# One-hot rows stored as bytes and loaded eight groups ahead, the groups' broadcast loaded two blocks ahead, in five graph convolutions

### What does this kernel compute?

```python
# typed (r0, r1); W: 8 x 16 x 16
x_src = x[src]
for r in range(8):
    msg = msg + jnp.where((edge_type == r)[:, None], x_src @ W[r], 0)
agg = jax.ops.segment_sum(msg * norm[:, None], dst, num_segments=6250)
# edge-conditioned (c0, c1, c2); ew: 8 x 256, eb: 256
W = (edge_attr @ ew + eb).reshape(E, 16, 16)
msg = jnp.einsum('ei,eio->eo', x[src], W)
agg = jax.ops.segment_sum(msg, dst, num_segments=6250)
```

### Which lines change?

The one-hot rows are stored in DRAM and kept in SBUF as bytes (U8) and no longer as bf16, in eight buffers of one group each and no longer four; their loads are issued eight groups ahead. `ra` gets four buffers, and both halves are loaded two blocks ahead, at the head of a loop step. `chain_keep_row` moves into the memory of `blockdiag`.

```diff
-        hots_d = dram("one_hot_rows_of_sources", (NBC * HG // 2, 128, 2, KT, 512), BF16)
+        hots_d = dram("one_hot_rows_of_sources", (NBC * HG // 2, 128, 2, KT, 512), U8)
...
-        cc_row = sb("chain_keep_row", [128, CH])
...
+        cc_row = blockdiag[:, :, :].rearrange("p g o -> p (g o)")
...
-        h_ra, h_rb = pair("h_ra"), pair("h_rb")
+        h_ra, h_rb = [sem(f"h_ra{k}") for k in range(4)], pair("h_rb")
...
-        h_ld = [Since(x) for x in l_st]
+        h_ld = [Since(x) for x in l_st + l_ms]
...
                 for k in range(4):
-                    hb.append(sb(f"{name}hb{k}", [128, 2 if make else 1, KT, 512], BF16, early))
+                    ra.append(sb(f"{name}ra{k}", [128, 2048], I16, early))
+                for k in range(4):
+                    hb.append(sb(f"{name}hb{k}", [128, 2, KT, 512], U8, early))
...
             def load_high(b, half):
-                if due(n := groups(b.on(-1), 4 * half + 4)):
+                if due(n := groups(b.on(-2), 4 * half + 4)):
                     SP.wait_ge(*h_mk.at(n))
                     SP.nop(nofuse=True)
                 for h in TWO:
                     of = pick_a[h, some(b, NG + 16 * half, 16), :].rearrange("(a t) c -> a (t c)", a=1)
-                    SP.dma_start(ra[half][64 * h:64 * h + 64, :], of.to_broadcast([64, 2048])).then_inc(h_ra[half].sem, 16)
+                    SP.dma_start(ra[2 * b.k + half][64 * h:64 * h + 64, :], of.to_broadcast([64, 2048]))\
+                        .then_inc(h_ra[2 * b.k + half].sem, 16)
...
                     if more:
+                        load_high(b.on(2), 0)
+                        load_high(b.on(2), 1)
                         load_ix(b.on(2))
                         load_low(b.on(2), 0)
                     if b.on(-1).exists():
                         store_sums(b.on(-1))
                     if more:
                         load_co(b.on(2))
-                        load_high(b.on(2), 0)
                         load_low(b.on(2), 1)
-                        load_high(b.on(2), 1)
...
-                if due(n := groups(b, q - 3)):
+                if due(n := groups(b, q - HG + 1)):
                     S.wait_ge(*h_cv.at(n))
-                S.dma_start(hb[q % 4][:, 0, :, :], stored_rows(b, q)).then_inc(h_ld[q % 4].sem, 16)
+                S.dma_start(hb[q // 2][:, q % 2, :, :], stored_rows(b, q)).then_inc(h_ld[q].sem, 16)
...
-                            load_rows(nx, p + 4)
+                            load_rows(nx, p + HG)
...
-                        V.wait_ge(*h_ra[q // 4].at(b.count(32, 32)))
+                        V.wait_ge(*h_ra[2 * b.k + q // 4].at(b.slot(32, 32)))
...
-                for q in range(4):
+                for q in range(HG):
                     load_rows(b, q)
```

More of the change, by code:

```diff
@@ L9 @@
 BF16 = mybir.dt.bfloat16
+U8 = mybir.dt.uint8
 F32R = mybir.dt.float32r
@@ L1371, in program @@
         c_gs = [[Since(x) for x in pair(n)] for n in ("c_typed_rows", "c_rows")]
-        h_ld = [Since(x) for x in l_st]
-        for x in h_ld:
-            x.base = 32 * NB0 // U0
+        h_ld = [Since(x) for x in l_st + l_ms]
+        for k, x in enumerate(h_ld):
+            x.base = (32 if k < 4 else 16) * NB0 // U0
         LOOP = dict(n=NBC, tb=TBC)
@@ L1405, in early_buffers @@
                     co.append(sb(f"{name}co{k}", [CH, TBC - Y0, 8], F32, early))
-                    ra.append(sb(f"{name}ra{k}", [128, 2048], I16, early))
                     if make:
@@ L1485, in first @@
                         load_low(b.on(1), half)
-                        load_high(b.on(1), half)
                 def body(b):
@@ L1592, in widen @@
                     else:
-                        S.wait_ge(*h_ld[q % 4].at(b.count(32, 16 * (q // 4) + 16)))
+                        S.wait_ge(*h_ld[q].at(b.count(16, 16)))
                     if due(n := groups(b, q - 1)):
                         S.wait_ge(*h_g.at(n))
-                    S.activation(hot_[q % 2][:, :, :], hb[q // 2 if make else q % 4][:, q % 2 if make else 0, :, :], ACT.Copy)\
+                    S.activation(hot_[q % 2][:, :, :], hb[q // 2][:, q % 2, :, :], ACT.Copy)\
                         .then_inc(h_cv.sem, 1)
@@ L1676, in mask @@
                         V.wait_ge(*h_sel.at(n))
-                    V.scalar_tensor_tensor(out=mx[q % (1 + LAG)][:, :], in0=ra[q // 4][:, 512 * (q % 4):512 * (q % 4) + 512],
+                    V.scalar_tensor_tensor(out=mx[q % (1 + LAG)][:, :], in0=ra[2 * b.k + q // 4][:, 512 * (q % 4):512 * (q % 4) + 512],
                                            scalar=pick_row[:, 0:1], in1=PS[:, 4 + q % 2, :],
@@ L1857, in prepare @@
                 load_ix(b.on(1))
+                for half in TWO:
+                    load_high(b.on(1), half)
                 for k in TWO:
                     load_co(b.on(k))
-                for q in range(4):
+                for q in range(HG):
                     load_rows(b, q)
@@ L1886, in whole @@
                 for of in h_ra:
-                    of.base += 32 * NBC
+                    of.base += 32 * NBC // 2
                 for of in make * h_rb:
                     of.base += 16 * NBC
-                for of in h_ld:
-                    of.base += 32 * NBC
+                for of in h_ld[0:4] if make else h_ld:
+                    of.base += 32 * NBC if make else 16 * NBC
                 for of in c_g:
```

### What does the profiler show before the change?

How to read it: one execution, slowest core, us unless ns; L and a number is a source line. 1 busy time by engine, 2 the same in 40 slices (tenths; PEclk the granted TensorE clock), 3 DMA queues, 4 the chain that set the end, 5 groups by cost and what they waited for, 6 DMA issues and landing times. The chain is left out here.

```text
span 11881.3 us, 165783 instructions
## 1 busy us (share of the span) xinstructions
PE 9463.9 (80%) x41198; PEld 6750.1 (57%) x41198; DVE 9248.9 (78%) x14740; ACT 8280.7 (70%) x16314; POOL 6990.6 (59%) x6233
## 2 busy tenths in 40 slices
PE   5888888888883288868885788887989699868986
PEld 2333333333331167757764677776777577757775
DVE  7999999999998877744443899995666566656665
ACT  4888888888883177747773788884777377737774
POOL 3444444456564177756665777772666466646665
PEclk7888888888886599979997999997999799979997
DMA  3555455455453377857883111112999589958995
GB/s 110 188 185 185 184 185 189 182 189 187 182 185 138 133 272 273 274 167 241 243 244 102 50 46 44 46 45 63 290 289 292 158 284 290 287 165 279 290 288 153
DMA packets 756460, 2256.61 MB, mean 190 GB/s; under 512 B 278617, under 2 KB 426734, under 8 KB 679886
## 3 DMA queue, kind: packets, MB, share of 16 engines
q10 hardware_dynamic: 161280, 1027.68, 24.6%
q1 hardware_dynamic: 394718, 984.91, 23.8%
q0 software_dynamic: 200304, 242.20, 9.3%
HBM read 1321.84 MB, written 932.33 MB: 190 GB/s over the span
## 5 line engine op out<-in xcount | busy, mean ns | idle before, releaser
L617 POOL DMA_INDIRECT h<-in_x,idx x1568 | 1678.2, 1070 | 1750.4 <-DVE PX L759 939.0
L707 ACT ACTIVATE PX<-PX,h 128x16 f32<-128x16 f32 x12544 | 2540.0, 295 | 29.7 <-issue 21.8
L1545 PE MATMUL PS<-every_weight,dstf 128*128 128x144 f32 (+1 forms) x8960 | 1279.9, 286 | 218.2 <-DVE dstf L1677 178.2
L1545 PEld LDWEIGHTS PS<-every_weight,dstf 128*128 128x128 f32 x8960 | 1221.6, 192 | 377.0 <-DVE dstf L1677 233.4
L2065 PE MATMUL PS<-mhr,lhs 128*128 128x392 f32 x6272 | 1260.3, 357 | 197.9 <-DVE lhs L2229 188.7
L2032 POOL DMA_INDIRECT myg<-node_table,mix x784 | 1116.9, 1425 | 427.4 <-issue 238.0
L654 PE MATMUL PS<-M,minus_ident 128*128 128x512 f32 x1568 | 1130.9, 843 | 279.4 <-DVE M L743 202.0
L2128 ACT ACTIVATE mhr<-mhb 128x1568 fp32r<-128x1568 bf16 x784 | 1142.5, 1506 | 291.3 <-DVE mhb L2219 255.7
L2065 PEld LDWEIGHTS PS<-mhr,lhs 128*128 128x128 f32 x6272 | 1147.1, 193 | 286.7 <-ACT mhr L2128 143.5
L642 PE MATMUL PS<-waug,efT 17*128 17x256 f32 x6272 | 986.1, 443 | 170.5 <-DVE e L719 129.8
L642 PEld LDWEIGHTS PS<-waug,efT 17*128 17x128 f32 x6272 | 655.6, 206 | 757.6 <-issue 397.2
(11 more groups left out here) (436 smaller groups left out, 20150.5 us busy)
## 6 DMA issues: line engine op xcount, KB each, us to landing
softmax_maxima<-M SPq DMA_DIRECT2D x196, 1024.0 KB
softmax_denominators<-ST SPq DMA_DIRECT2D x196, 1024.0 KB
softmax_numerators<-ST SPq DMA_DIRECT2D x196, 1024.0 KB
one_hot_rows_of_sources<-r0hb ACTq DMA_DIRECT2D x224, 896.0 KB
r1hb<-one_hot_rows_of_sources ACTq DMA_DIRECT2D x224, 896.0 KB
c0hb<-one_hot_rows_of_sources ACTq DMA_DIRECT2D x224, 896.0 KB
c1hb<-one_hot_rows_of_sources ACTq DMA_DIRECT2D x224, 896.0 KB
c2hb<-one_hot_rows_of_sources ACTq DMA_DIRECT2D x224, 896.0 KB
```

What stands on the lines that cost most here:

```text
L617: PO.indirect_dma_start(h[b.k][:, q, :], None, io["x"], bass.IndirectOffsetOnAxis(ap=idx[b.k][:, q:q + 1], axis=0))\
L707: act = S.activation(PX[b.k][:, 1, t, D * i:D * i + D], PX[b.k][:, 0, t, D * i:D * i + D], ACT.Copy, scale=h[b.k][:, t, i:i + 1])
L1545: mm = PE.matmul(weighed(q)[:, r, 0:R * D], mx[q % (1 + LAG)][:, 128 * r:128 * r + 128], every[:, 0:R, :].rearrange("p r o -> p (r o)"))
```

### How long did it take before?

| | us |
|---|---|
| median of 3 runs (lowest, highest) | 11886.17 (11878.58, 11907.14) |
| the profiled execution, its own time | 11882.51 |
| its span | 11881.3 |

### What did the forecast say?

PE was taken as the convolutions' busiest engine, with most of the rest stalls behind transfers. Gains of 360 us in four stages less 50 us in r0 gave 310 us, to 11575 us; range 11400 to 11790 us, 8 times in 10.

### Did it help?

Change in run time: +0.14%.

The kernel takes 11902.1 us (median of 24 runs, 11881.48 to 11930.28) against 11883.79 us before (24 runs): ratio 1.0014, 95% interval 1.0008 to 1.0021. 360 us were forecast from four stages, and the profiles show 13 in those four and a loss of 22 in r0.

A forecast was written before the change was run, and what follows sets the result against it.

The forecast's parts named there:

- 360 us: Forecast gain: 90 us in each of the stages c0, c1, c2 and r1.
- reading waits that end at "remote" as late transfers: In c1, waits that no engine releases were read as late broadcast and one-hot rows, nearly vanishing with the change.
- 118.5 us of mask waits: In 850 us of c1, masks wait 118.5 us, read as the late broadcast.
- 62.9 us of widening waits: In 850 us of c1, the widening waits 62.9 us, read as late one-hot rows.
- DMA share: Share of c1's time with DMA engines busy, forecast to fall from 0.90 to 0.65 to 0.7.
- The bound on the gain: PE's own 945 us leaves only 100 us of the stage to win, though the waits scale to 223 us.
- The cost in r0: Byte output slows VectorE's one-hot operation from 490 to about 700 ns: 165 us more VectorE work, 50 us of loss.
- one element at a time: Rival in r0: VectorE needs 1225 ns for 1024 elements, 576 us more work, kernel about 12090 us; slower had 0.09.

### Why was the prediction wrong?

**The cause of the null result is GpSimd's gathers, not the transfers that the change relieves.** A block makes 24 gathers of 1.08 us, 0.3 us apart, so 33.1 us of GpSimd's time, beside PE's 32.4 us (906 us for 28 blocks without gathers), in a block of 37.4 us. The gathers hold up PE, or the signals of its finished work, and the other engines wait for those: in c1, 36% of PE's recorded signals came over 1 us after the modelled end of the matmul, and with half the gathers left out 2% did. With half the gathers left out the changed kernel took 11261.14 us beside 11814.91 us for the kernel before, as little as with all of them left out (11264.53 us), and r1, c0, c1 and c2 fell to 905 to 910 us, PE's own time. With the one-hot and broadcast loads of the loops left out instead, and every gather kept, the gain was only 0.30% (interval 0.19 to 0.41%), and 29% of the signals were still late. GpSimd was not the limit by its own rate: VectorE never waited for gathered rows.

**The step that failed: reading waits that end at "remote" as late transfers.** The prediction took c1's 118.5 us of mask waits and 62.9 us of widening waits (of 850 us), which no engine of the profile ended, for a broadcast and one-hot rows that came late, and took 360 us of gain in four stages from it. Support for that was a DMA share of 0.90. The changed kernel brought the share to 0.66, as forecast, and loaded everything earlier; the four stages gained 13 us in all. The masks' "remote" waits fell to 79.7 us, but all their waits together were 205.7 us before and 207.2 us after; the rest had only moved to PE's name. With the loads left out altogether the "remote" waits of 850 us were 98.7 us of the masks and 80.7 us of the widening; with the loads kept and half the gathers left out they were 10.7 and 6.0 us. In the timeline after, a mask that needed no new load began 5.3 us after the end of the last PE work that it needed. A hint stood in the trace before: in r1 (5300 to 6300 us) VectorE's scaling of the picked rows, which needs a load once in a block, waited 257.3 us for "remote" in 58 waits, more than two for each of its 26 or so blocks.

**The bound on the gain was near, its owner wrong.** The prediction held that PE's 945 us leave some 100 us of a stage to win. With half the gathers left out a stage falls by 130 us, to 906 us. It falls further than to 945 us because PE's own time is not fixed: 4,657 matmuls of c1 took 945 us before, at a mean granted clock of 0.96, and 4,628 took 893 us there, at 1.00. And the idle time of a stage did not lie between PE and the loads. PE at 90% busy was no proof of a PE-bound stage either: with 4 of 13 pick matmuls left out, 1050 us of PE issue in all, the kernel gained 44 us in its one run, at a granted clock in c1 of 0.90 beside 0.96.

**The cost in r0 was mis-sized, and did not matter here.** The prediction had the byte form at about 700 ns for 490 ns, 165 us more for VectorE and 50 us more for the stage. It measured 755 ns, so VectorE's 784 operations went from 354.9 to 563.5 us, 209 us more. The stage took 22 us longer in the first comparison and 1041 us beside 1032 to 1036 us for the other stages in the second; halving the comparisons left it at 1039 us. VectorE at 0.94 busy still fitted under the pace of the gathers. It would not with the gathers thinned: r0 then stands at 1004 us with VectorE busy 0.99, about 100 us above its neighbours. The forecast of "one element at a time" (1225 ns) did not come. The Trainium skill, VectorE: DVE Perf Modes, section "The perf-mode tier table", gives tensor_scalar its highest rate on bf16 data in SBUF and half of that on fp32; 755 ns for 1024 elements stands near this case's fp32 form (626 ns for 896), so the trace agrees with a fall by one tier for a byte output, a type that the table does not list.

**The two parts, each alone.** Bytes without the early loads: ratio 0.9996 (0.9987 to 1.0006). Bytes and the early broadcast: 0.9995 (0.9986 to 1.0005). The whole change again, on an occasion of its own: 1.0002 (0.9992 to 1.0011), against 1.0014 (1.0008 to 1.0021) in the first comparison. Whether the change costs 0.1% at all is left open; it gives nothing.

**What stays open** is how gathers reach PE. It is not their bytes: r1 gathers rows of 16 numbers and c1 rows of 144, and both lose the same 130 us. It is not the load on the DMA engines: PE was slowest at a DMA share of 0.26. It is not a price for each gather, since half of them cost nothing. It looks like a backlog, which is an argument and no measurement: with the pacing waits taken away the kernel took 14138.96 us, and in the run of gathers that was looked at PE went on as usual for ten microseconds or so and then issued 21 matmuls in 15 us. What is queued there no run shows. Nor does the trace tell whether PE's work or only its signal is late in the paced kernel. The gathers were thinned in the changed kernel alone; that they held the kernel before in the same way is read from its stages of the same length and its signals as late (36% and 37%).

### What carries over to other kernels?

A wait that ends at "remote" or at a PE signal that comes microseconds after PE's work is not a late transfer until a wait on that transfer is shown; add up all waits of the instruction before and after, since they change names. Before relieving the busiest-looking resource, leave out the loads, then the gathers, then some PE work, each once: here these gave 36, 547 and 44 us, at busy shares (DMA 0.90 in the kernel before, GpSimd about 0.68, PE 0.90) that would have put the gathers last. Where GpSimd issues indirect DMAs in a steady stream, fewer of them, or gaps between them, can be worth more than bytes saved.

### What did the runs show of the hardware?

- Some ten microseconds into a run of back-to-back indirect DMAs from GpSimd (0.94 us each, 0.3 us apart) PE issued 21 matmuls in 15 us, against 44 in 8 us after the run, for the most part with no wait in the profile to tell of it. Spaced out to three in a group of 4.7 us they cost 130 us of a stage of 1035 us, and half that number cost nothing.
- With those gathers PE's recorded signals came over 1 us after the matmul's modelled end in 36% of cases in c1 (134 of 369), up to 6.4 us; with half of them in 2% (9 of 422). VectorE's and ScalarE's came within 0.06 us throughout.
- Bunching them cost more than their number: taking the pacing waits away, with the same gathers, made the kernel 20% slower (14138.96 us beside 11814.91 us), where leaving all of them out made it 5% faster.
- ScalarE's widening of 3584 elements to fp32r takes 3.20 us from bf16 and from bytes. VectorE's compare of 1024 int16 elements takes 480 ns (median) into bf16, 746 ns into bytes.
